# q and k projected into the row-max banks, row tiles placed around unit 2, folded values first at the turn

## The edit

q and k are projected into the bank of the row tiles of the same half (0 or 1). The bank keeps two pairs of counters, one for the row tiles and one for the projections; before a projection TensorE waits until the last row tile of its half has been read, and before the next row tile or turn in that bank until the projection has been read. The table of row tiles now gives two numbers per unit, the tiles before the scores and those after them; three pairs have none before the late place of unit 2. At the turn of the loop VectorE makes the four low parts of the folded values first and then mixes the last quad of the image before; ScalarE moves the high parts of the mix between the copies of the diffused values. Hunks that only rename `K` to `K[half]`, and the same table loop before the first batch, are left out below.

```diff
@@ -165,12 +166,20 @@
 
-ROW_TILES = ((2, 1, 0, 2, 1, 1, 2, 1, 1, 1, 0, 1, 1, 2, 0, 0),
-             (0, 1, 1, 2, 1, 1, 2, 1, 1, 1, 0, 2, 2, 1, 0, 0),
-             (0, 0, 2, 2, 1, 1, 1, 2, 1, 0, 0, 2, 2, 2, 0, 0),
-             (0, 0, 2, 2, 2, 2, 1, 2, 1, 0, 0, 2, 1, 1, 0, 0))
-ROWS = [[range(sum(tiles[:u]), sum(tiles[:u + 1])) for u in range(UNITS)] for tiles in ROW_TILES]
-assert all(sum(tiles) == 2 * NT and sum(tiles[:TURN_AT]) >= NT and not sum(tiles[LAST_TURN_AT:]) for tiles in ROW_TILES)
+ROW_TILES = (((0, 1), (1, 0), (0, 1), (1, 0), (0, 1), (1, 0), (0, 1), (1, 0), (0, 1), (1, 0), (0, 1), (1, 1), (0, 1), (1, 1), (0, 0), (0, 0)),
+             ((0, 0), (0, 0), (0, 1), (1, 0), (0, 1), (1, 1), (0, 1), (1, 1), (0, 1), (1, 0), (0, 1), (1, 1), (0, 1), (1, 1), (0, 0), (0, 0)),
+             ((0, 0), (0, 0), (0, 1), (1, 0), (0, 1), (1, 0), (0, 1), (1, 0), (1, 1), (1, 0), (1, 1), (1, 1), (0, 1), (1, 1), (0, 0), (0, 0)),
+             ((0, 0), (0, 0), (0, 1), (1, 0), (0, 1), (1, 1), (0, 1), (1, 1), (0, 1), (1, 0), (0, 1), (1, 1), (0, 1), (1, 1), (0, 0), (0, 0)))
+
+
+def rows_at(pair, u):
+    starts = list(itertools.accumulate(sum(ROW_TILES[pair], ()), initial=0))
+    return [range(*starts[2 * u + late:2 * u + late + 2]) for late in range(2)]
+
+
+for tiles in ROW_TILES:
+    assert sum(sum(tiles, ())) == 2 * NT and not sum(sum(tiles[LAST_TURN_AT:], ()))
+    assert sum(sum(tiles[:TURN_AT], ())) + tiles[TURN_AT][0] >= NT
 
@@ -425,13 +434,14 @@
                 for u in range(UNITS):
-                    if u == TURN_AT:
-                        keys[0].append(("turn", 2 * pair))
-                    if u == LAST_TURN_AT:
-                        keys[1].append(("turn", 2 * pair + 1))
-                    for r in ROWS[pair - 1][u]:
-                        for half in range(2):
-                            keys[half].append(("rows", 2 * pair + r // NT, r % NT))
+                    for late, tiles in enumerate(rows_at(pair - 1, u)):
+                        if late and u == TURN_AT:
+                            keys[0].append(("turn", 2 * pair))
+                        if late and u == LAST_TURN_AT:
+                            keys[1].append(("turn", 2 * pair + 1))
+                        for r in tiles:
+                            for half in range(2):
+                                keys[half].append(("rows", 2 * pair + r // NT, r % NT))
             return keys
@@ -472,7 +482,8 @@
 
-        K = Uses(sem("quad_ready"), sem("quad_free"), bank[3], ["means"] + [(quad, *j) for quad in range(2) for j in QK])
+        K = [Uses(sem(f"quad{k}_ready"), sem(f"quad{k}_free"), bank[k],
+                  ["means"][k:] + [(quad, which, k) for quad in range(2) for which in range(2)]) for k in range(2)]
         Q = ring("post", 6, post_keys(POST["pe"]), post_keys(LAST_POST["pe"]))
@@ -532,13 +543,6 @@
 
-        def quad_used_at(b, n):
-            if n in SECOND_QUAD_AT:
-                return b, (1, *SECOND_QUAD_AT[n])
-            if n in FIRST_QUAD_AT:
-                return b + 1, (0, *FIRST_QUAD_AT[n])
-            return (b + 1, "means") if n == MEANS_AT else None
-
         def next_pair(b, pair):
@@ -801,15 +806,15 @@
                 n = slice(half * HALF, (half + 1) * HALF)
-                K.wait_free(pe, b, (quad, which, half))
-                three(K.tile[:, :], [(wh[:, k, o], wl[:, k, o], xh[:, k, n], xl[:, k, n]) for k in range(CT)], 0)\
-                    .then_inc(K.ready, 1)
+                K[half].wait_free(pe, b, (quad, which, half))
+                three(K[half].tile[:, :], [(wh[:, k, o], wl[:, k, o], xh[:, k, n], xl[:, k, n]) for k in range(CT)], 0)\
+                    .then_inc(K[half].ready, 1)
 
             def group_means(b):
                 pe.wait_ge(gstat_made, b + 1)
-                K.wait_free(pe, b, "means")
-                pe.matmul(K.tile[:, 0:2 * CT], group_mean[:, :], gstat[:, :, :].rearrange("p a c -> p (a c)"),
-                          start=True, stop=True).then_inc(K.ready, 1)
+                K[0].wait_free(pe, b, "means")
+                pe.matmul(K[0].tile[:, 0:2 * CT], group_mean[:, :], gstat[:, :, :].rearrange("p a c -> p (a c)"),
+                          start=True, stop=True).then_inc(K[0].ready, 1)
 
@@ -841,12 +846,19 @@
 
+            quads = {}
+
+            def after_quad(half):
+                if half in quads:
+                    K[half].wait_drained(pe, *quads.pop(half))
+
             def row_scores(b, h, t):
                 s = h % QUAD
                 if t == 0:
                     pe.wait_ge(stacked[s], FREE_DMA + b * 96 + (h // QUAD + 1) * 48)
                 for half in range(2):
                     M[half].wait_free(pe, b, ("rows", h, t))
+                    after_quad(half)
                     pe.matmul(M[half].tile[:, :], stack[s][0:SHIFT, 0, t * P:(t + 1) * P],
@@ -855,6 +867,7 @@
                 M[h % 2].wait_free(pe, b, ("turn", h))
+                after_quad(h % 2)
                 pe.transpose(M[h % 2].tile[0:NT, 0:P], mrow[:, h % 2, :], ident[:, :])\
@@ -902,15 +915,13 @@
 
-            def scores(b, pair, u, quad_used):
+            def scores(b, pair, u):
                 half, t = unit_of(u)
                 for ab in range(2):
                     s = (2 * pair + ab) % QUAD
                     if u == 0:
                         pe.wait_ge(shift_in, FREE_DMA + (b * NH + 2 * pair + ab + 1) * 32)
                     T[ab].wait_free(pe, b, ("score", pair, u))
-                    if ab and quad_used is not None:
-                        K.wait_drained(pe, *quad_used)
                     pe.matmul(T[ab].tile[:, :], stack[s][0:STACK, 1, t * P:(t + 1) * P],
@@ -939,10 +950,10 @@
                         to = next_pair(b, pair)
-                        for r in ROWS[pair][u][:-1]:
+                        for r in rows_at(pair, u)[0]:
                             row_scores(to[0], to[1] + r // NT, r % NT)
-                    used = quad_used_at(b, n - 1)
-                    scores(b, pair, u, used if used is not None and (used[0] is b or ahead) else None)
+                            done = to[0], ("rows", to[1] + r // NT, r % NT)
+                    scores(b, pair, u)
                     if n % 2 and n >= 3:
@@ -953,20 +964,26 @@
                             turn(to[0], to[1] + 1)
-                        for r in ROWS[pair][u][-1:]:
+                        for r in rows_at(pair, u)[1]:
                             row_scores(to[0], to[1] + r // NT, r % NT)
+                            done = to[0], ("rows", to[1] + r // NT, r % NT)
                     if n in SECOND_QUAD_AT:
-                        T[1].wait_drained(pe, b, ("score", pair, u))
-                        project_qk(b, 1, *SECOND_QUAD_AT[n])
+                        which, half = SECOND_QUAD_AT[n]
+                        M[half].wait_drained(pe, *done)
+                        project_qk(b, 1, which, half)
+                        quads[half] = b, (1, which, half)
                     if ahead:
                         if n == MEANS_AT:
-                            T[1].wait_drained(pe, b, ("score", pair, u))
+                            M[0].wait_drained(pe, *done)
                             group_means(b + 1)
+                            quads[0] = b + 1, "means"
                         if n in FIRST_QUAD_AT:
                             if FIRST_QUAD_AT[n] == (0, 0):
                                 pe.wait_ge(xl_made, (b + 2) * CT)
-                            T[1].wait_drained(pe, b, ("score", pair, u))
-                            project_qk(b + 1, 0, *FIRST_QUAD_AT[n])
+                            which, half = FIRST_QUAD_AT[n]
+                            M[half].wait_drained(pe, *done)
+                            project_qk(b + 1, 0, which, half)
+                            quads[half] = b + 1, (0, which, half)
                     if with_post:
@@ -1186,14 +1204,14 @@
                     copy_v(b, 3)
-                    vf_hi(b, 0)
-                    vf_hi(b, 1)
+                    for j in range(4):
+                        vf_hi(b, j)
+                    copy_diffused(b, 0, 0)
                     mix_hi(b - 1, 1, 0)
-                    vf_hi(b, 2)
+                    copy_diffused(b, 0, 1)
                     mix_hi(b - 1, 1, 1)
-                    vf_hi(b, 3)
-                    for j in range(4):
-                        copy_diffused(b, j // 2, j % 2)
+                    for s in range(2):
+                        copy_diffused(b, 1, s)
                 for n in range(ALL_UNITS):
@@ -1396,20 +1414,18 @@
                 if with_post:
-                    vf_lo(b, 0)
-                    mix_on(dve, b - 1, 1, 0)
-                    vf_lo(b, 1)
-                    mix_on(dve, b - 1, 1, 1)
-                    vf_lo(b, 2)
-                    mix_lo_on(dve, b - 1, 1, 0)
-                    vf_lo(b, 3)
-                    mix_lo_on(dve, b - 1, 1, 1)
+                    for j in range(4):
+                        vf_lo(b, j)
```

(42 more changed lines are left out.)

## What the kernel has to compute

```python
# layer 0, per image: 8 heads of 32 channels
x = x + _L0_conv_ref(_gn(x), ...)
qkv = einsum('bchw,oc->bohw', x, qkv_w) + qkv_b
attn = softmax(einsum('bnd,bmd->bnm', q, k) / sqrt(hd))
attn_out = einsum('bnm,bmd->bnd', attn, v)
v_diff = L_hat @ L_hat @ L_hat @ v        # 1024 x 1024 Laplacian of the grid
out = proj(alpha * attn_out + (1 - alpha) * v_diff)
# layer 1: attention in a window of +-3 tokens, then 8 gated experts
t = t + _L1_attn_ref(_ln_t(t), ...)
t = t + _L1_ffn_ref(_ln_t(t), ...)
```

## The kernel as it stood

| | before |
|---|---|
| time, median of 3 | 3191.3 us |
| time of the profiled execution | 3169.64 us |
| its span | 3168.0 us |
| PE busy | 2873.1 us (91%) |
| DVE busy | 1738.9 us (55%) |
| ACT busy | 1604.2 us (51%) |
| POOL busy | 1018.5 us (32%) |
| mean granted TensorE clock | 0.96 |
| L850, row tiles: matmul | 1024 of 468 ns; idle before 95.1 us |
| L914, scores: matmul | 1024 of 470 ns; idle before 67.1 us |
| L1363, row max: reduce of 128x512 | 1024 of 685 ns; idle before 468.1 us |
| PE busy from 560 to 790 us | 208.76 of 230 us |
| PE busy from 2100 to 3168 us (experts) | 1053.60 of 1068 us |

### Profiler output for the unedited kernel

How to read it: one execution, slowest core, us unless ns; L and a number is a source line. 1 busy time by engine, 2 the same in 40 slices (tenths; PEclk the granted TensorE clock), 3 DMA queues, 4 the chain that set the end, 5 groups by cost and what they waited for, 6 DMA issues and landing times. The chain is left out here.

```text
span 3168.0 us, 41743 instructions
## 1 busy us (share of the span) xinstructions
PE 2873.1 (91%) x14260; PEld 1938.8 (61%) x14260; DVE 1738.9 (55%) x3164; ACT 1604.2 (51%) x2892; POOL 1018.5 (32%) x559
## 2 busy tenths in 40 slices
PE   3788899899899899899899997789999999999998
PEld 3434555555555555555555553558888888888887
DVE  3544555555555555555555552236666666666666
ACT  1344455455455455455455463425555555555554
POOL 3364464464464464464464443400000000000000
PEclk9989899899999999899999997869999999999999
DMA  3112113113114113113113113110000010000000
GB/s 103 30 25 67 21 21 106 22 21 98 31 21 108 21 21 103 25 21 96 32 21 94 21 21 93 67 42 20 34 7 33 7 40 33 7 33 15 32 20 13
DMA packets 40195, 130.51 MB, mean 41 GB/s; under 512 B 6728, under 2 KB 16080, under 8 KB 34768
## 3 DMA queue, kind: packets, MB, share of 16 engines
q1 hardware_dynamic: 35536, 111.54, 13.0%
q0 software_dynamic: 4480, 16.78, 2.0%
HBM read 43.89 MB, written 33.55 MB: 24 GB/s over the span
## 5 line engine op out<-in xcount | busy, mean ns | idle before, releaser
L1363 DVE TENSOR_REDUCE row_max<-bank 128x1 f32<-128x512 f32 x1024 | 659.1, 685 | 468.1 <-PE bank L850 467.2
L731 POOL TENSOR_TENSOR prob_even<-prob_even,prob_odd 128x1024 f32<-128x1024 f32 x240 | 566.4, 2371 | 597.5 <-PE bank L871 582.5
L850 PE MATMUL bank<-stack 96*128 96x512 f32 x1024 | 417.9, 468 | 95.1 <-DVE row_max L1363 37.7
L914 PE MATMUL bank<-stack 98*128 98x512 f32 x1024 | 417.9, 470 | 67.1 <-DVE qk_parts L1306 54.2
L1173 ACT ACTIVATE prob_even<-bank 128x512 f32<-128x512 f32 x512 | 281.2, 598 | 248.0 <-PE bank L914 247.0
L850 PEld LDWEIGHTS bank<-stack 96*128 96x128 f32 x1024 | 181.6, 196 | 361.5 <-DVE row_max L1363 153.8
L1173 ACT ACTIVATE prob_odd<-bank 128x512 f32<-128x512 f32 x512 | 280.7, 596 | 174.0 <-PE bank L914 170.6
L1716 POOL DMA_DIRECT2D out<-tokens x16 | 11.7, 733 | 1069.5 <-DVE tokens L1868 1069.5
L1812 ACT ACTIVATE z<-z,norm_shift,norm_scale 128x512 f32<-128x512 f32 x256 | 199.4, 779 | 259.0 <-DVE h_lo L1856 259.0
L1801 ACT ACTIVATE z<-z,norm_shift,norm_scale 128x512 f32<-128x512 f32 x256 | 199.0, 777 | 224.3 <-DVE h_lo L1843 166.5
L914 PEld LDWEIGHTS bank<-stack 98*128 98x128 f32 x1024 | 190.8, 196 | 186.3 <-issue 100.0
(11 more groups left out here) (207 smaller groups left out, 5204.0 us busy)
## 6 DMA issues: line engine op xcount, KB each, us to landing
stack<-qk_parts SPq DMA_DIRECT2D x192, 256.0 KB, 4.9
xin<-x SPq DMA_DIRECT2D x8, 1024.0 KB, 5.0
normed_sum_over_batches<-xn_padded POOLq DMA_DIRECT2D x8, 1024.0 KB, 12.5
x<-x SPq DMA_DIRECT2D x8, 1024.0 KB, 5.0
tokens_after_attention<-x SPq DMA_DIRECT2D x8, 1024.0 KB, 3.9
tokens_normed<-xn_padded SPq DMA_DIRECT2D x8, 1024.0 KB, 8.4
x_normed<-tokens_normed SPq DMA_DIRECT2D x8, 1024.0 KB, 4.8
tokens<-tokens_after_attention SPq DMA_DIRECT2D x8, 1024.0 KB, 4.8
```

Of the source, the lines that this page charges most:

```text
L731: pool.tensor_tensor(even, even, prob_at(pair, u), ALU.add).then_inc(prob_summed, 1)
L850: pe.matmul(M[half].tile[:, :], stack[s][0:SHIFT, 0, t * P:(t + 1) * P], stack[s][0:SHIFT, 1, half * HALF:(half + 1) * HALF], start=True, ...
L914: pe.matmul(T[ab].tile[:, :], stack[s][0:STACK, 1, t * P:(t + 1) * P], stack[s][0:STACK, 0, half * HALF:(half + 1) * HALF], start=True, st ...
L1363: dve.tensor_reduce(mx[:, h % 2, t, half:half + 1], M[half].tile[:, :], AXX, ALU.max)\
```

## Timing with the edit

Slower: a run takes 0.81% more time than it did.

The kernel got slower: 3214.16 us (median of 7 runs, 3202.21 to 3227.68) against 3187.78 us (median of 7, 3175.26 to 3194.06) in the same comparison, a ratio of 1.0081, 95% interval 1.0052 to 1.0111.

What follows compares the result with a forecast made beforehand. TensorE was taken to bound the attention phase, with only waits moving. Gains 2.5 + 1.8 + 1.5 + 0.6 less 3.5 make 2.9 us per batch, times 7.5 is 22, less 5: 17 us, so 3174 us (3140 to 3198).

Steps and rivals of the forecast that it cites:

- the 5 us that the prediction charged for it: First batch: without window work between neighbouring row tiles, their wait costs about 5 us more.
- The step on the other side: Neighbouring row tiles wait far oftener: at worst 21 us more per batch; at a third, about 3200 us; slower 0.23.
- neighbouring row tiles: Even unit's last tile, next unit's first: 25 neighbours per batch against 13, wait grows 3.5 us per batch.
- the wait for the stacks: Row tiles beginning at unit 2, behind the scores, find stacks nearly landed: 1.8 of 2.8 us per batch won.
- The projections: q and k share no bank with the scores; the row tile waits instead: 2.5 us per batch won.
- about 146 us of idle time: TensorE, 200 to 1940 us: nearly all its idle time stands in a few waits, some 19 us per batch.
- The wait behind the turn of the maxima: No row tile stands right behind the turn any more: 1.5 of 2.0 us per batch won.
- that for the folded values: Folded values made first at the turn: 0.6 of 1.7 us per batch won.

## Review

### Why the prediction was wrong

The forecast was 3174 us in a range of 3140 to 3198 us, faster with a chance of 0.60. Measured were 3214.2 us against 3187.8 us, 0.8% slower.

**The main cause is TensorE's clock, which the prediction left out.** It priced each wait by its length and kept the time of the matmuls fixed. In the changed kernel's trace batches 1 to 6 spend 201 us at half clock, before 85 us. One and the same batch of code took 227.0 us with 35.0 us at half clock and 237.1 us with 61.4 us, so one us at half clock costs 0.38 us in that stretch; a straight line through the spans of all 77 runs on record, each kernel with a level of its own, gives 0.35. The added 116 us cost 40 to 44 us by that; those six batches grew by 38.4 us, 35.2 us of it busy time of TensorE. The runs without a trace agree: by the mean clock of each, the median run of the changed kernel has 405 us at half clock and that of the kernel before 293 us, and the 112 us more are 39 us at 0.35. The Trainium skill (TensorE: Matmul & The Clock Gate, "A second HAM failure mode: psum-queue depth-cycling") tells of a kernel in which frequent short idling between groups of matmuls makes the clock swing between its levels. The trace shows such swings: behind a stall of 1.35 us in batch 2 the clock is 0.50 in the next 3.3 us, and behind the same stall in batch 1 it stays at 1.00.

**What the rearrangement itself gained is small.** In batch 1 both kernels spend 17.1 us at half clock, and both take 238.9 us: no gain inside the batch. The median run got 28 us slower while its clock cost 39 us, and the straight line puts the gain at equal clock at 8 us; so an estimate is 8 to 11 us, where 17 us were forecast. A good part of it was won once, ahead of the first batch, and the prediction had no term for it: 6.3 us of waiting for the reads of q and k are gone there, and the first batch begins 9.4 us earlier. That batch itself took 227.0 us in place of 223.3 us, with 6 us less at half clock; the 5 us that the prediction charged for it were about right.

**The falls come from the new table of row tiles, above all its row for pair 3**, where nothing is projected; 75 of the 116 us more at half clock stand in that pair and the other 41 us in pair 2. The old row put two tiles each into units 2 to 5; the new one puts one or two there and more later. TensorE then came to the turn of the window attention in unit 4 1.35 us before ScalarE's probabilities, and half clock followed in five batches of six (27 of the 79 us of pair 3). The largest part of pair 3's half clock, 34 us, begins in unit 12 without a stall just before it; the old row hasn't got it, and why the new one has stays open. Pair 3 of a batch took 49.0 us at a clock of 0.86, before 43.6 us at 1.00. With the old row for pair 3 alone the changed kernel took 3188.7 us, 25.5 us less; with the old rows of pairs 1 and 3 it took 3175.8 us (ratio to before 0.9974, interval 0.9960 to 0.9989), so the row for pair 1 cost another 13 us; the kernel before with the new table alone took 3231.8 us. With 22 useless matmuls per batch put ahead of the stalls the changed kernel got faster, 3189.2 us; with the same ones put elsewhere it got slower, 3232.9 us.

**The step on the other side named the wrong mechanism.** The prediction saw the danger in neighbouring row tiles that wait for the row maxima. These waits grew only from 28.7 us to 39.4 us, 1.5 us per batch where it had priced 3.5 us.

**Waits that moved were counted as gone.** Row tiles begin later in pair 1, and the wait for the stacks fell as forecast and further, 21.0 to 1.4 us, 2.7 us per batch (forecast 1.8). But the tile had also covered a wait, as far as the waits show (they come and go with the rows of the table): TensorE now arrives at the window attention before ScalarE is done, 2.69 us in unit 2 of pair 1 and 1.35 us in unit 4 of pair 3. 4.1 us in all became 29.8 us, 3.5 us per batch, and this term was missing from the sum. With the old rows for pairs 1 and 3 those waits were down to 1.8 us and 17.2 us of waits for stacks were back.

**The projections: right in kind, too large in size.** The scores no longer wait for the reads of q and k, and the row tile does instead, as forecast. The wait fell from 48.8 us in 49 cases to 43.7 us in 36, 0.7 us per batch where 2.5 was forecast; each that is left became longer, 1.2 us instead of 1.0.

The prediction also read its rows a little too widely: it set about 146 us of idle time to a few waits, but the five rows that it names sum to 126.5 us, and TensorE was idle for 163 us of the stretch. Its sum doesn't use that figure.

**The smaller terms held or were somewhat too large.** The wait behind the turn of the maxima fell by 1.4 us per batch (forecast 1.5); that for the folded values by 0.4 us (forecast 0.6). These waits together, with the window attention's, fell by 0.2 us per batch, not 2.9 (the sums divided by the 7.3 batches of the stretch), so even without the clock the batches would have gained hardly anything of what was forecast.

Pair 2 got half clock too, none before and 41 us in six batches after, and 37 us are left with the old rows of pairs 1 and 3. The table is enough for it: the kernel before with the new table alone has 48 us there. Whether the new banks alone would do the same was not tried, and the old row for pair 2 was not put back.

### What to carry to other kernels

Where TensorE is over 90% busy and the profile shows its clock near 1, a change of order must be judged by what it does to the granted clock, stretch by stretch, and not by the sum of waits alone: here the idle time stayed the same, 295 and 293 us, and the kernel lost 26 us. Before moving work away from a place, look at what it covered there; look at the granted clock by stretch first when busy time grows with an unchanged number of instructions. The length of a stall doesn't tell by itself: one of 2.69 us in pair 1 left the half-clock time of that pair about as it was (30.7 us before, 27.3 us after), and one of 1.35 us in pair 3 was followed by half clock in five batches of six. A stall that can't be removed may be worth filling, even with work that nobody reads, as long as it stands in the stall.

### What the runs showed of the hardware that was not expected

- Added matmuls made a kernel faster: 22 per batch of 128x512 ahead of stalls, 3214.2 down to 3189.2 us; the same 22 elsewhere 3232.9 us.
- Behind a stall of 1.35 us, with TensorE busy 2.16 of 3.60 us around it, a stretch of 3.3 us ran at half clock with TensorE busy throughout. In another batch of the same trace the same stall, busy 2.25 of 3.60 us, was followed by no half clock.
- In the changed kernel half clock also began where TensorE had been busy 3.40 of 3.40 us just before, with 16 single-column matmuls among its work (unit 12 of pair 3, five batches of six). With the old row for pair 3 the same matmuls were followed by none.
- A us at half clock cost 0.38 us, less than a half, in the first batch (227.0 and 237.1 us): TensorE's busy time grew by 11.4 us for 26.4 us more at half clock, and 1.3 us of that was taken from its idle time. Over all runs the cost was 0.35 us per us.
- The same code can meet the clock differently from run to run: the first batch, 227.0 us at 0.92 and 237.1 us at 0.87.
